# A decoder layer's prologue in another order: squares behind their silus, four norms in its middle

## What was changed

The slots of the norms and of the first sequence's products become lists, one slot for each stage. The four squares are put behind the silus that they read (the squares of the queries go to a tile, Ex, of their own), the four sums, logarithms, exponentials and scalings to slots 9.1 to 9.6, between the fifth projection and the sixth. The low parts of x go to slot 3.6 instead of 16, behind the first square. Two unit fills go to slot 0.5, ahead of the softplus, the third to 7.5, the fourth to 20, at the end; the first sequence's masks go to slot 12, its matrix products to 15 and 15.5, the rest of it to 17.5 to 19.

```diff
-FIRST_SLOTS = [0, 0, 0, 0, 0, 2, 4, 6, 8, 10, 12, 14, 1, 3, 4, 5, 7, 16, 21,
-               19, 24, 20, 22, 20, 2, 6, 10, 15]
+N_FIRST = [[3.5, 9.1, 9.1, 9.1], [5.5, 9.2, 9.2, 9.2], [7.5, 9.3, 9.3, 9.3], [9.5, 9.4, 9.4, 9.6]]
+ROW_FIRST = [[12, 17.6, 15, 18, 18.1], [15.5, 18.2, 18.5, 19], [17.5, 18, 18.2]]
+FIRST_SLOTS = [[0, 3.6], [0, 3.6], [0, 3.6], [0, 3.6], 0, 2, 4, 6, 8, 10, 12, 14, 1, 3, 4, 5, 7,
+               N_FIRST[0], N_FIRST[1], N_FIRST[2], N_FIRST[3], ROW_FIRST[0], ROW_FIRST[1], ROW_FIRST[2],
+               0.5, 0.5, 7.5, 20]
...
-    table = sorted((min(slot + lag, end), n, k, name, engine) for n, (job, slot) in enumerate(zip(jobs, slots))
+    table = sorted((min(slot[k] if isinstance(slot, list) else slot + lag, end), n, k, name, engine)
+                   for n, (job, slot) in enumerate(zip(jobs, slots, strict=True))
...
+        def squares(t, hf, i):
+
+            if first(i) and t:
+                return Ex[hf][:, :, 0:S]
+            return sq[hf][:, :].rearrange("p (b t) -> p b t", b=2)
...
-                            if not first(i) or t:
+                            if not first(i):
 
                                 pool.wait_ge(rn_done[hf], i * 2 + t)
-                            nc.gpsimd.tensor_tensor(sq[hf][:, :], kq, kq, ALU.mult).then_inc(sq_done[hf], 1)
+                            to = squares(t, hf, i)
+                            kq = kq.rearrange("p (b t) -> p b t", b=2)
+                            nc.gpsimd.tensor_tensor(to, kq, kq, ALU.mult).then_inc(sq_done[hf], 1)
...
-                        nc.tensor.matmul(PJ[r][:, :], ones, sq[hf][:, :], start=True, stop=True).then_inc(pj_full[r], 1)
+                        nc.tensor.matmul(PJ[r][:, :].rearrange("p (b t) -> p b t", b=2), ones, squares(t, hf, i),
+                                         start=True, stop=True).then_inc(pj_full[r], 1)
```

## The program it belongs to

```python
qkv = x @ Wqkv                                   # 1024 tokens, 256 -> 8192
mixed = _causal_conv_silu(qkv, conv_w, seq_idx)  # 4 taps, then silu
q, k, v = jnp.split(mixed, [key_dim, 2 * key_dim], axis=-1)
g = -jnp.exp(A_log) * jax.nn.softplus(x @ Wa + dt_bias)
beta = jax.nn.sigmoid(x @ Wb)
q = _l2norm(q) * DK ** (-0.5)                    # x * rsqrt(sum(x * x) + 1e-6)
k = _l2norm(k)
# then, per token: S = S * exp(g) + k (v - k S) beta;  o = q S
```

## Baseline

| what | number |
|---|---|
| median of 3 runs | 1282.61 us (1281.93 to 1285.77) |
| profiled execution: its own time, its span | 1284.13 us, 1282.3 us |
| busy share PE / DVE / ACT / POOL | 94% / 80% / 76% / 53% |
| PE busy, tenths, in the first four slices of 32 us | 5, 5, 6, 9 |
| granted TensorE clock, tenths, in the same slices | 9, 7, 7, 9 |
| L544 square on POOL, mean | 1040 ns |
| L548 scale on POOL, mean | 1276 ns |
| L909 tap on DVE, mean | 741 ns |
| first-round projection L996, four matmuls, at 29.27 us and at 34.33 us | 3.62 us and 1.88 us |

### One profiled run, no edit

The page is one execution under the profiler, slowest core; times in us unless marked ns, Lnnn a source line. Parts: engine busy times, 40 slices in busy tenths (PEclk is TensorE's granted clock), DMA queues, the critical chain, the costliest instruction groups (busy, mean ns, idle before and its releaser), DMA issues. The chain is left out here.

```text
span 1282.3 us, 31891 instructions
## 1 busy us (share of the span) xinstructions
PE 1204.2 (94%) x10716; PEld 991.3 (77%) x10716; DVE 1025.1 (80%) x2233; ACT 977.9 (76%) x1807; POOL 685.9 (53%) x805
## 2 busy tenths in 40 slices
PE   5569999999999999999999999999999968989996
PEld 3246888888888888888888888888888857778885
DVE  5548898999999999999898989999998855553335
ACT  3659998999998999998999999999989623244432
POOL 1254666656666566565756666666665321035552
PEclk9779999999999999999999999999999998979999
DMA  3110102010101011110202020101010002011100
GB/s 98 46 44 15 51 8 62 18 49 16 49 16 49 16 49 29 37 49 16 66 0 66 0 66 16 49 16 49 16 49 9 2 10 82 1 50 50 49 0 33
DMA packets 52764, 44.87 MB, mean 35 GB/s; under 512 B 14288, under 2 KB 48336, under 8 KB 52720
## 3 DMA queue, kind: packets, MB, share of 16 engines
q1 hardware_dynamic: 51744, 44.20, 11.6%
q10 hardware_dynamic: 976, 0.10, 0.1%
HBM read 43.11 MB, written 1.18 MB: 35 GB/s over the span
## 5 line engine op out<-in xcount | busy, mean ns | idle before, releaser
L909 DVE SCALAR_TENSOR_TENSOR cv<-PJ,cw,cv 128x510 f32<-128x510 f32 (+2 forms) x384 | 284.3, 741 | 14.2 <-ACT cv L635 10.4
L726 ACT CAST both<-PS 128x512 f16<-128x512 f32 x320 | 185.5, 585 | 30.0 <-PE PS L1084 29.4
L926 DVE TENSOR_TENSOR Zn<-PS,lev 128x256 f16<-128x256 f32 x384 | 155.4, 419 | 36.9 <-PE PS L1073 35.4
L544 POOL TENSOR_TENSOR sq<-KQ 128x512 f32<-128x512 f32 x64 | 66.6, 1040 | 166.9 <-ACT ln L670 85.1
L889 DVE TENSOR_TENSOR AP<-PJ,Ex 128x512 f32<-128x512 f32 (+1 forms) x256 | 130.8, 548 | 15.8 <-PE PJ L1035 13.5
L1049 PE MATMUL PJ<-wO,yT 128*128 128x256 f32 x512 | 137.6, 393 | 0.0
L1084 PE MATMUL PS<-both,Zn 128*128 128x64 f16 x1536 | 129.9, 193 | 0.2 <-DVE Zn L926 0.2
L876 DVE SCALAR_TENSOR_TENSOR acc<-PJ,rs,acc 128x256 f32<-128x256 f32 x256 | 121.8, 477 | 2.7 <-PE PJ L1049 0.6
L1082 PE MATMUL PS<-Zn,both 128*128 128x64 f16 x1280 | 114.3, 193 | 6.2 <-POOL both L588 4.5
L1084 PEld LDWEIGHTS PS<-both,Zn 128*128 128x128 f16 x1536 | 101.1, 98 | 21.6 <-issue 13.7
L1073 PEld LDWEIGHTS PS<-both,Ah 128*128 128x128 f16 x1536 | 79.8, 98 | 47.8 <-issue 27.0
(11 more groups left out here) (198 smaller groups left out, 3582.0 us busy)
## 6 DMA issues: line engine op xcount, KB each, us to landing
Gb<-g_rows SPq DMA_DIRECT2D x32, 512.0 KB, 4.5
wA<-in_L_attn_Wqkv SPq DMA_DIRECT2D x64, 128.0 KB, 2.2
wZ<-in_L_attn_Wz SPq DMA_DIRECT2D x16, 256.0 KB, 2.7
wO<-in_L_attn_Wout SPq DMA_DIRECT2D x16, 256.0 KB, 2.7
wg<-in_L_ffn_Wg SPq DMA_DIRECT2D x8, 256.0 KB, 2.8
wu<-in_L_ffn_Wu SPq DMA_DIRECT2D x8, 256.0 KB, 3.1
wd<-in_L_ffn_Wd SPq DMA_DIRECT2D x8, 256.0 KB, 2.7
acc<-in_x SPq DMA_DIRECT2D x2, 512.0 KB, 5.6
```

What stands on the lines that cost most here:

```text
L726: nc.scalar.copy(new_columns(both[b], st[1]), PS[b][:, :].rearrange("p (x b w) -> p x b w", x=2, w=1 << st[1])).then_inc(act_step[b], 1)
L909: nc.vector.scalar_tensor_tensor(cv[hf][:, :, s:S], src, cw[:, t, TAPS - 1 - s:TAPS - s], cv[hf][:, :, s:S], ALU.mult, ALU.add).then_inc(p ...
L926: nc.vector.tensor_tensor(parted(Zn[:, b, n - 1, :, :], n, 0), packed(PS[b][:, 0:4 * H], n), mask.to_broadcast((P, 4, H >> n, 1 << n)), AL ...
```

## A guess before measuring

Between 25 and 80 us no engine is full; the order of the streams bounds the start. Nothing won at the first set's start, then 3.6 us behind it, kept by the rounds: 1278.5 us, range 1273.5 to 1284.

## Measured

The edit hardly moved the run time (-0.45%).

The changed kernel takes 1278.12 us (median of nine runs, 1275.52 to 1280.62), the kernel before in the same comparison 1284.08 us (nine runs, 1281.2 to 1290.73). The ratio is 0.9955 with a 95% interval of 0.9936 to 0.9974: 5.8 us less, between 3.3 and 8.2. The profiled execution took 1280.55 us, with a span of 1278.8 us.

A forecast was written before the change was run, and what follows sets the result against it.

The forecast's parts named there:

- No gain until the second query silu: Prologue up to 42.10 us: TensorE's projections and VectorE's masks were said to hold the stream, so nothing gained until there.
- the sum behind the silu: Prologue after 42.10 us: norms, projections, taps, silus, table loads, exponentials and decays added up to a start near 71.7 us.
- From that silu to the first set's start: Prologue from 42.10 us: fourth norm ends near 54.0, next tap near 56.1, first set starts near 71.7 us.
- Nothing won: At the first set's start: near 71.7 us forecast against 71.50 before, so no gain at that point.
- The gain behind the start: After the diagonal, near 71 us: GpSimd has only two masks left, so TensorE's wait ends near 76, 3.6 us earlier.
- The rounds kept it: Rounds behind the prologue: expected to keep the 3.6 us earlier point, giving 1278.5 us.
- The other side: Prologue: late fill constants or more projection drag by the fourth norm slip the start 4 us past the gain; 1287 us, slower 0.10.

## Review

### Why the prediction was right, but for one step

The forecast was 1278.5 us, 4.1 less than the 1282.61 of before; measured were 1278.12, 5.8 us less by the ratio of 0.9955 (0.9936 to 0.9974). The steps of the forecast add up to 3.6 us; the last 0.5 has no term of its own.

Three points in time tell the parts apart, each read in one traced execution: the second query silu on ScalarE; the first set's start on TensorE (a set is one sequence's triangular products in one round); and the first solved product, the first one that needs the tile that GpSimd transposes.

The main cause: the change saves no work. The first solved product starts 5.52 us earlier (79.64 us to 74.12), and the rounds, in which TensorE is over 90% busy, keep such a lead: 5.94 us are left at the last of their 64 sets. Three moves make it. With the unit fills and the low parts of x moved and the norms left at the end, 4.05 of the 5.52 us were there, and the kernel took 0.9973 of the time before (0.9963 to 0.9983), 3.5 us less. Putting the norms into the middle added 1.47 us net. So at this point the larger part came from what the change does beside the norms.

- **"No gain until the second query silu" failed.** The step said that TensorE's projections and VectorE's masks (its comparisons of token positions with the sequences' bounds) held the stream until 42.10 us. They did hold it, but VectorE's masks were themselves held up: two scalar_tensor_tensor took 2.77 us beside GpSimd's subtractions of the low parts of x, and 1.00 us once these were moved. The silu came at 40.19, 1.91 us earlier; with the low parts alone put back it was at 41.45, so they account for 1.26 us. The other 0.65 stood with TensorE's clock: the projection on the way took 3.04 us instead of 3.62. This, and not the sum behind the silu, is what the forecast of 76 us for the first solved product (74.12 measured) was short of. That the forecast of 1278.5 us still came within 0.4 us of the measured 1278.12 is luck: the gain was larger than forecast (5.8 against 4.1 us), and the kernel before came out slower in the comparison (1284.08) than the 1282.61 that the forecast started from.
- **From that silu to the first set's start it was right.** 29.6 us were forecast (42.10 to 71.7), 29.5 measured (40.19 to 69.67). ScalarE waited 4.56 us for the fourth norm's sum, as said (some 4.5). Moving that norm's square ahead of the three scales took 6.5 us off the start (8.55 in all, of which that execution had 2.08 from its first projection) and brought the kernel to 1271.41 us, ratio 0.9911 (0.9896 to 0.9927): the wait was on the path.
- **What the sum held without a price of its own: the fills.** "Nothing won" at the first set's start was a balance. The norm stretch with its two added table loads costs, and the fills that left the silus pay for it. (Three of the four fills lay between silus; the first, at 27.42 us, stood ahead of the first silu.) Putting the fills alone back in the changed kernel made the start 4.03 us later (73.70), one run of 1281.35 us. Leaving the norms at the end made it 2.23 us earlier (67.44).
- **The gain behind the start was right.** The forecast was a first solved product 3.6 us earlier with a start 0.2 later, 3.8 us between the two, since GpSimd has only two masks between the diagonal and the transposed tile. Start to first solved product shrank from 8.14 us to 4.45, 3.7 us; with the norms at the end it stayed at 8.15, so it is the norms, with the first sequence's products that move with them, that make it.
- **The rounds kept it, as said.** The spread of the runs (1275.52 to 1280.62) is nearly as wide as the whole gain; the parts are told apart at points of the traces, not by the time. The norms' net 1.47 us in particular is within the overlap of the two intervals, and the fills alone moved in the kernel before gave 3.09 us at the first solved product but only 0.9 us of time (2.1 faster to 0.4 slower), which stays open.
- **The other side did not come.** The constants for the fills were there (the fills started at 17.45 us without a wait). The fourth norm dragged the projections by about what was forecast: the first tap behind it came 14.2 us after the second query silu (54.34 less 40.19), 14.0 were forecast.

### What to carry to other kernels

In a prologue, look for idle time of an engine ahead of a wait (here 6.37 us before the softplus) and put there the independent work that now lies between steps of the chain (here fills of 2.74 us between silus). When a chain is put in one stretch, check the order on every engine's stream: one square behind three scales cost 6.5 us at the start of the rounds, as much as the whole change had won (5.8 us of time). An engine that has nothing to do with the chain may still slow it: compare the duration of the same instruction with and without the other engine beside it.

### What the runs showed of the hardware

VectorE's operations on float32 tiles in SBUF took 2.8 to 3.8 times as long beside GpSimd's subtractions: a tensor_scalar 1.31 to 1.32 us against 0.35, two scalar_tensor_tensor 2.77 against 1.00. GpSimd lost little: four subtractions took 5.17 us beside the masks, 5.15 in the changed kernel, and 4.96 in the kernel with the low parts alone moved. VectorE's taps, whose first input lies in PSUM, ran beside the same subtractions at full speed: two took 1.53 us there and 1.53 us elsewhere. The Trainium skill's page "SBUF — State Buffer", section "Who interferes with whom", says that a VectorE instruction with two SBUF inputs contends with a GpSimd instruction that reads SBUF, and that one with at most one SBUF input, outside the two-port modes, does not. For the scalar_tensor_tensor, with two SBUF inputs, and for the taps, with one, this case's traces agree, by the numbers above. The tensor_scalar reads a single SBUF tile beside a scalar for each partition and was held as well. A tensor_scalar of 128x512 in SBUF took 0.43 us where a tensor_tensor of that size took 0.69, which would fit a two-port mode, but no run here shows in which mode it ran.

A table load of ScalarE took 1.28 us, and the logarithm behind it started 1.29 us after the load did (40.84 to 42.13). The Trainium skill's page "ScalarE activation tables: per-element evaluation and per-set limits", section "What a function is on this engine", puts two functions of different sets one table load, 1283 ns, apart; the trace agrees.

From 25 us on TensorE's granted clock went up and down between its two levels (1.2 and 2.4 GHz, rows of 0.50 and 1.00) through the prologue, and when it rose for good differed: the window from 79 to 89 us has 0.51 in the trace of before, 0.97 where only the fills were moved and 1.00 in the changed kernel. In the prologue an earlier start of a few microseconds can so look larger or smaller in a single trace than the runs confirm.
